# One place for every part and tile in each engine's order, in place of stage beginnings plus offsets

### What is the reference?

```python
# feed-forward, on LN(x), added with factor 0.5
x_prev = x shifted by one token
xr = mu_r * x + (1 - mu_r) * x_prev;  xk = mu_k * x + (1 - mu_k) * x_prev
out = sigmoid(xr @ W_r.T) * (square(relu(xk @ W_k.T)) @ W_v.T)

# attention, on LN(x); 16 heads of 16 channels, 40 offsets o: 0..32 and 48, 64, 96, 128, 192, 256, 384
for i, o in enumerate(OFFSETS):
    lg = (q . shift(k, o)) * inv * (1 + q . scale_embed[i]) + pos_bias[i]     # -1e30 where pos < o
p = softmax(logits over the offsets)
out = sum over i of p[i] * shift(v, o_i), times if_gain
return (out * sigmoid(x @ gate_w.T + gate_b)) @ out_w.T + out_b

x = x + 0.5 * ffn(LN(x));  x = x + attn(LN(x));  x = x + 0.5 * ffn(LN(x))
```

### What does the change do?

`STAGES` goes, and a table gives every part eight places, one for each tile. `place` reads it. All functions of the parts, their waits, tiles and sizes stay. Since `order`, `earlier` and `X_USE` are worked out from `place`, the orders on the five engines change, and with them the counts that some waits ask for. Lines of parts that the text doesn't speak of are left out.

```diff
-STAGES = (
-    ((0.000, 27.795, 88.607, 117.549, 167.770, 192.393, 225.184, 295.108),
-     {"f0_stats": 11.367, "f0_nrm": 42.534, "f0_norm": 66.884, "f0_T": 87.864, "f0_xT": 91.739, "f0_diff": 108.195,
-      "f0_mix": 146.233, "f0_kr": 200.609, "f0_act": 218.214, "f0_v": 231.480, "f0_end": 238.183}),
-    ((0.000, 31.496, 72.705, 116.326, 157.640, 196.299, 238.436, 278.909),
-     {"zero": 236.767, "a_stats": 270.981, "a_nrm": 281.625, "a_norm": 317.707, "a_T": 328.269, "ob": 328.685,
-      "a_xT": 342.422, "qk": 350.292, "q": 363.462, "k": 365.401, "vg": 374.858, "kbd": 378.138, "V": 380.146,
-      "scores": 381.073, "gate": 384.792, "ssb": 385.986, "vstore": 387.229, "sstore": 388.137, "near": 408.123,
-      "vload": 413.137, "vp": 459.083}),
-    ((0.000, 33.645, 76.557, 123.065, 156.412, 195.834, 241.615, 307.668),
-     {"prod": 371.779, "far": 386.731, "fsb": 395.802, "farT": 401.401, "flg": 410.166}),
-    ((0.000, 40.780, 84.211, 123.198, 162.385, 202.463, 247.163, 313.032),
-     {"mask": 383.592, "qs": 405.525, "mult": 410.588, "bias": 412.991, "mx": 419.031, "sub": 419.968, "exp": 428.978,
-      "sum": 433.681, "rcp": 445.663, "p": 448.310}),
-    ((0.000, 42.870, 83.456, 125.606, 161.337, 203.265, 288.255, 379.598),
-     {"pstore": 450.186, "fpv": 468.958, "ftok": 474.927, "pload": 478.646, "pv": 519.200, "at": 526.365,
-      "out": 539.344, "x_att": 543.823}),
-    ((0.000, 38.247, 90.197, 133.598, 218.386, 257.969, 344.929, 388.523),
-     {"f1_stats": 558.076, "f1_nrm": 598.242, "f1_norm": 601.095, "f1_T": 627.096, "f1_xT": 637.055,
-      "f1_diff": 651.478, "f1_mix": 655.932, "f1_kr": 722.990, "f1_act": 764.607, "f1_v": 767.925, "f1_end": 785.486,
-      "f1_store": 1613.208}),
-)
+PLACES = {
+    "f0_nrm": (-263.532, -36.697, 46.906, 91.133, 204.455, 210.773, 275.022, 308.270),
+    "f0_norm": (-113.195, -73.534, 42.295, 104.105, 150.066, 206.129, 275.728, 350.589),
...
+    "f0_diff": (81.421, 90.143, 186.814, 231.837, 281.347, 301.433, 308.517, 397.451),
+    "f0_kr": (106.885, 204.557, 252.500, 285.650, 341.272, 389.184, 424.081, 471.043),
+    "f0_act": (143.590, 184.370, 257.253, 300.017, 330.169, 413.891, 434.380, 489.261),
...
+    "f0_v": (224.100, 241.023, 312.632, 360.488, 363.483, 418.586, 460.991, 530.040),
+    "a_stats": (242.747, 278.762, 331.457, 358.763, 427.395, 442.381, 501.561, 556.355),
...
+    "sstore": (289.640, 452.258, 472.485, 510.145, 570.216, 597.635, 638.850, 675.098),
+    "a_nrm": (303.446, 308.130, 317.770, 415.846, 466.177, 482.720, 490.319, 596.980),
+    "prod": (309.687, 349.250, 457.083, 483.268, 558.819, 581.997, 630.054, 693.615),
...
+    "mask": (318.772, 367.922, 433.831),
+    "ob": (321.518, 407.283, 424.974, 509.181, 541.524, 589.278, 598.078, 608.621),
+    "q": (343.609, 374.091, 419.841, 460.728, 511.937, 544.347, 593.629, 639.336),
+    "k": (345.282, 380.151, 425.547, 461.377, 515.482, 560.440, 596.714, 652.836),
+    "qk": (346.084, 380.044, 413.532, 458.938, 495.515, 553.697, 603.202, 647.239),
+    "kbd": (350.239, 398.177, 446.753, 486.557, 536.365, 571.064, 632.732, 660.248),
+    "vg": (350.498, 401.744, 448.079, 487.057, 542.847, 573.011, 640.279, 662.841),
+    "ssb": (367.403, 413.841, 448.042, 502.345, 541.897, 586.011, 633.319, 677.521),
+    "gate": (369.344, 425.046, 454.120, 501.367, 541.609, 592.185, 642.823, 686.934),
+    "near": (374.164, 468.056, 473.003, 513.231, 589.307, 599.151, 653.263, 696.329),
...
+    "scores": (378.098, 408.401, 459.132, 512.041, 549.943, 584.668, 644.627, 666.228),
+    "far": (381.960, 422.081, 467.764, 509.545, 548.205, 577.769, 640.604, 699.491),
...
+    "V": (403.098, 412.217, 458.868, 499.648, 536.806, 576.325, 625.305, 654.605),
+    "mult": (404.069, 455.586, 494.873, 531.976, 567.714, 617.508, 650.834, 703.489),
...
+    "sub": (422.394, 481.895, 506.487, 547.511, 590.796, 635.572, 670.272, 729.674),
+    "sum": (424.150, 489.510, 513.049, 554.041, 595.542, 640.536, 685.208, 735.609),
...
+    "vstore": (439.685, 459.970, 504.947, 538.609, 588.411, 635.861, 656.186, 702.023),
+    "vload": (440.532, 469.039, 534.472, 552.458, 625.130, 654.344, 770.014, 838.019),
+    "p": (445.632, 491.668, 518.898, 562.400, 616.867, 650.454, 705.260, 756.370),
...
+    "pstore": (470.883, 507.432, 565.581, 589.942, 636.357, 668.120, 841.474, 863.072),
+    "ftok": (488.211, 507.196, 549.054, 613.159, 637.674, 680.079, 756.239, 914.358),
+    "pload": (504.885, 544.376, 589.636, 634.307, 664.321, 702.552, 850.769, 869.722),
+    "at": (511.052, 551.668, 599.634, 647.546, 719.024, 736.851, 815.502, 938.398),
+    "pv": (515.845, 554.232, 609.472, 661.414, 695.294, 731.880, 825.627, 941.947),
+    "x_att": (517.422, 580.227, 629.417, 687.331, 742.332, 797.930, 868.248, 1057.640),
+    "out": (535.227, 565.767, 634.396, 667.621, 739.784, 802.022, 835.876, 1006.096),
+    "f1_stats": (585.055, 633.577, 651.808, 694.252, 770.955, 884.875, 928.575, 1071.755),
...
+    "f1_kr": (728.936, 757.641, 874.862, 875.460, 1095.311, 1104.480, 1146.197, 1184.878),
...
+    "f1_v": (802.981, 833.346, 880.144, 969.241, 1126.827, 1139.003, 1202.870, 1274.267),
...
+}
 
 ONLY_FIRST = {"zero": 1, "mask": MASKED}
 
 
 def place(part, t):
 
-    for begins, parts in STAGES:
-        if part in parts:
-            return begins[t] + parts[part]
+    return PLACES[part][t]
 
 
 def order(*parts):
```

More of the change, by code:

```diff
@@ L63, in wait @@
         eng.wait_ge(sem, value)
-STAGES = (
[4 rows of a table removed]
-     {"zero": 236.767, "a_stats": 270.981, "a_nrm": 281.625, "a_norm": 317.707, "a_T": 328.269, "ob": 328.685,
-      "a_xT": 342.422, "qk": 350.292, "q": 363.462, "k": 365.401, "vg": 374.858, "kbd": 378.138, "V": 380.146,
-      "scores": 381.073, "gate": 384.792, "ssb": 385.986, "vstore": 387.229, "sstore": 388.137, "near": 408.123,
-      "vload": 413.137, "vp": 459.083}),
-    ((0.000, 33.645, 76.557, 123.065, 156.412, 195.834, 241.615, 307.668),
-     {"prod": 371.779, "far": 386.731, "fsb": 395.802, "farT": 401.401, "flg": 410.166}),
-    ((0.000, 40.780, 84.211, 123.198, 162.385, 202.463, 247.163, 313.032),
-     {"mask": 383.592, "qs": 405.525, "mult": 410.588, "bias": 412.991, "mx": 419.031, "sub": 419.968, "exp": 428.978,
-      "sum": 433.681, "rcp": 445.663, "p": 448.310}),
-    ((0.000, 42.870, 83.456, 125.606, 161.337, 203.265, 288.255, 379.598),
-     {"pstore": 450.186, "fpv": 468.958, "ftok": 474.927, "pload": 478.646, "pv": 519.200, "at": 526.365,
-      "out": 539.344, "x_att": 543.823}),
[4 rows of a table removed]
-)
+PLACES = {
[11 rows of a table added]
+    "a_stats": (242.747, 278.762, 331.457, 358.763, 427.395, 442.381, 501.561, 556.355),
+    "zero": (268.345,),
+    "sstore": (289.640, 452.258, 472.485, 510.145, 570.216, 597.635, 638.850, 675.098),
+    "a_nrm": (303.446, 308.130, 317.770, 415.846, 466.177, 482.720, 490.319, 596.980),
+    "prod": (309.687, 349.250, 457.083, 483.268, 558.819, 581.997, 630.054, 693.615),
+    "a_norm": (315.616, 340.476, 383.734, 433.500, 475.694, 512.151, 533.244, 576.911),
+    "a_T": (317.738, 375.286, 405.003, 446.083, 477.474, 518.655, 541.869, 602.194),
+    "a_xT": (318.351, 361.181, 407.535, 440.974, 495.079, 530.628, 539.872, 591.649),
+    "mask": (318.772, 367.922, 433.831),
[4 rows of a table added]
+    "kbd": (350.239, 398.177, 446.753, 486.557, 536.365, 571.064, 632.732, 660.248),
[3 more added lines that the diff above has]
+    "near": (374.164, 468.056, 473.003, 513.231, 589.307, 599.151, 653.263, 696.329),
+    "fsb": (375.807, 431.423, 473.453, 506.971, 541.132, 581.983, 637.224, 699.869),
+    "scores": (378.098, 408.401, 459.132, 512.041, 549.943, 584.668, 644.627, 666.228),
+    "far": (381.960, 422.081, 467.764, 509.545, 548.205, 577.769, 640.604, 699.491),
+    "qs": (393.689, 447.261, 487.948, 522.954, 563.915, 634.840, 648.914, 671.244),
+    "farT": (400.274, 444.854, 475.100, 518.765, 552.729, 619.135, 653.898, 708.649),
+    "flg": (402.784, 443.270, 496.653, 535.095, 543.271, 625.897, 663.544, 700.613),
+    "V": (403.098, 412.217, 458.868, 499.648, 536.806, 576.325, 625.305, 654.605),
+    "mult": (404.069, 455.586, 494.873, 531.976, 567.714, 617.508, 650.834, 703.489),
+    "bias": (407.729, 460.075, 502.835, 539.989, 570.550, 620.267, 652.127, 709.335),
+    "mx": (412.074, 463.837, 505.988, 543.220, 585.463, 633.883, 668.150, 727.474),
+    "sub": (422.394, 481.895, 506.487, 547.511, 590.796, 635.572, 670.272, 729.674),
+    "sum": (424.150, 489.510, 513.049, 554.041, 595.542, 640.536, 685.208, 735.609),
+    "exp": (434.242, 486.895, 533.909, 570.045, 592.288, 636.310, 689.100, 722.631),
+    "rcp": (435.335, 491.236, 515.525, 557.759, 607.422, 644.421, 697.324, 740.013),
+    "vstore": (439.685, 459.970, 504.947, 538.609, 588.411, 635.861, 656.186, 702.023),
+    "vload": (440.532, 469.039, 534.472, 552.458, 625.130, 654.344, 770.014, 838.019),
+    "p": (445.632, 491.668, 518.898, 562.400, 616.867, 650.454, 705.260, 756.370),
```

(5 more changed lines are left out.)

### What does the profiler show before the change?

The page is one execution under the profiler, slowest core; times in us unless marked ns, Lnnn a source line. Parts: engine busy times, 40 slices in busy tenths (PEclk is TensorE's granted clock), DMA queues, the critical chain, the costliest instruction groups (busy, mean ns, idle before and its releaser), DMA issues.

```text
span 200.4 us, 4438 instructions; the slowest of 8 cores (191.4 to 200.4 us)
## 1 busy us (share of the span) xinstructions
PE 169.3 (84%) x1626; PEld 128.7 (64%) x1626; DVE 151.1 (75%) x277; ACT 89.6 (45%) x233; POOL 115.4 (58%) x132
## 2 busy tenths in 40 slices
PE   7896891499893892599999999998598997999993
PEld 7685791388583581476766667576455673968881
DVE  5659945002879995794999989899988899897333
ACT  2545802749374590266456374445243151321620
POOL 8639607939376878238938948917935714712300
PEclk9999998569999998568888888888678888888888
DMA  4995630024134947776765874968265535401011
GB/s 71 238 276 179 189 115 25 9 108 113 46 121 120 122 123 169 91 172 160 95 185 154 100 215 121 166 144 165 34 193 146 64 107 73 140 1 55 1 54 52
DMA packets 48637, 23.59 MB, mean 118 GB/s; under 512 B 36808, under 2 KB 44584, under 8 KB 48616
## 3 DMA queue, kind: packets, MB, share of 16 engines
q1 hardware_dynamic: 48616, 23.31, 49.9%
HBM read 13.57 MB, written 9.73 MB: 116 GB/s over the span
## 4 chain that ended last, share of the span: by engine, by line
PE 32%; DVE 19%; DMA 18%; SPq 14%; issue 10%; ACT 4%; POOL 1%; DVEq 0%; POOLq 0%
DMA lg<-scores 9%; PE psK L780 4%; PE psV L887 4%; DMA ob<-out_bias 4%; DMA probabilities<-ex 3%; PE psK L768 3%; SPq L281 3%; PE psK L771 3%; SPq L293 3%; DVE xk L397 3%; PE psQ L786 3%; PE psQ L906 3%; DVE sm L473 3%; PE psS L835 2%; DVE ftok L491 2%
## 5 line engine op out<-in xcount | busy, mean ns | idle before, releaser
L559 POOL TENSOR_TENSOR prod<-kT,qT 128x512 f32<-128x512 f32 (+1 forms) x24 | 36.1, 1539 | 6.6 <-ACT qT L659 3.6
L491 DVE TENSOR_REDUCE ftok<-fpv 128x256 f32<-128x1792 f32 x8 | 27.2, 3403 | 0.0
L829 PE MATMUL psS<-kbd,qT 64*32 64x128 f32 x64 | 8.4, 337 | 21.0 <-DVE lg L442 14.2
L572 POOL TENSOR_TENSOR fpv<-Vm,ex 128x512 f32<-128x512 f32 x16 | 19.5, 1238 | 9.1 <-DVE ex L484 9.1
L525 POOL TENSOR_TENSOR f_rstd<-f_mv,mhalf 128x1 f32<-128x1 f32 x16 | 10.8, 672 | 19.6 <-DVE f_mv L378 19.5
L786 PEld LDWEIGHTS psQ<-a_xT,w 128*128 128x128 f32 x128 | 19.2, 237 | 4.2 <-issue 4.2
L406 DVE SCALAR_TENSOR_TENSOR rv<-th,psK 128x256 f32<-128x256 f32 x16 | 6.7, 416 | 19.7 <-PE psK L780 19.7
L786 PE MATMUL psQ<-a_xT,w 128*128 128x128 f32 x128 | 20.7, 329 | 0.6 <-DVE X L506 0.6
L619 ACT ACTIVATE f_xn<-X,f_shift,f_rstd 128x256 f32<-128x256 f32 x16 | 9.6, 602 | 23.2 <-POOL f_shift L527 23.2
L397 DVE SCALAR_TENSOR_TENSOR xk<-dx,muk,f_xT 128x128 f32<-128x128 f32 x32 | 14.2, 485 | 7.0 <-POOL dx L544 7.0
L780 PE MATMUL psK<-wv,ka 128*128 128x256 f32 x64 | 18.8, 421 | 0.7 <-ACT ka L637 0.5
(11 more groups left out here) (84 smaller groups left out, 381.1 us busy)
## 6 DMA issues: line engine op xcount, KB each, us to landing
scores<-ssb SPq DMA_DIRECT2D x8, 512.0 KB, 3.2
pk<-probabilities SPq DMA_DIRECT2D x24, 128.0 KB, 3.4
lg<-scores SPq DMA_DIRECT2D x8, 264.0 KB
probabilities<-ex SPq DMA_DIRECT2D x8, 264.0 KB, 6.0
Vm<-values SPq DMA_DIRECT2D x8, 256.0 KB, 4.0
w<-w_qkvg SPq DMA_DIRECT2D x1, 1024.0 KB, 8.3
probabilities<-pk SPq DMA_DIRECT2D x2, 512.0 KB
values<-V SPq DMA_DIRECT2D x8, 128.0 KB, 2.9
```

The source lines that it names most:

```text
L491: nc.vector.tensor_reduce(ftok[:, t % 2, :], fpv[:, :, :].rearrange("p o d -> p d o"), AX.X, ALU.add).then_inc(S["ftok"], 1)
L559: last = nc.gpsimd.tensor_tensor(prod[:, :, k:k + n, :], keys, qT[:, t % 2, :, :].unsqueeze(2) .to_broadcast([P, DC, n, P]), ALU.mult)
L572: last = nc.gpsimd.tensor_tensor(fpv[:, k:k + n, :].rearrange("p o (h d) -> p o h d", d=HD), src.rearrange("p o (h d) -> p o h d", d=HD), ...
L829: nc.tensor.matmul(psS[q_rows, r, col:col + half], q, flat(kbd[k_rows, 1 - t % 2, ch, P - SUB:P, :]), start=True, stop=True)
```

### What were the times without the change?

| what | before |
|---|---|
| median of 3 runs | 202.39 us (202.05 to 202.6) |
| profiled execution, span of its slowest core (core 5) | 200.4 us |
| spans of the 8 cores in it | 191.4 to 200.4 us |
| busy: TensorE / VectorE / GpSimd / ScalarE | 169.3 / 151.1 / 115.4 / 89.6 us |
| VectorE busy, by 20 us stretch from 0 to 180 us | 13.8, 9.9, 8.8, 17.7, 15.8, 19.1, 19.4, 17.9, 19.0 us |
| TensorE busy, by the same stretches | 16.2, 12.6, 19.0, 12.7, 17.5, 19.4, 19.2, 16.6, 18.9 us |
| granted TensorE clock, by the same stretches | 1.00, 0.83, 0.91, 0.96, 0.71, 0.81, 0.81, 0.76, 0.81 |

### What was predicted before the run?

The fill was taken to bound the kernel to about 50 us, VectorE to 167 us, then TensorE. Sum: 202.4 - 4.5 - 3.5 + 2 + 1 = 197.4 us, range 192 to 202.5.

### What happened to the run time?

Run time went down by 4.2%.

The kernel after takes 194.62 us in the median (192.3 to 195.83), the kernel before, beside it, 202.22 us. The ratio is 0.958, with a 95% interval of 0.948 to 0.968: 4.2% or about 8.5 us faster. The profile is of core 1, the slowest of its execution.

A forecast was written before the change was run, and what follows sets the result against it.

The forecast's parts named there:

- First gain, the fill: Up to about 50 us: ob behind both GpSimd parts, q and k before f0_norm; q at about 29.5 us, scores' trip 4.5 us sooner.
- the 12.6 us wait: VectorE's wait in the fill; f0_v of tile 4 ahead of scores and far should cut most; overlaps the scores' trip, not added.
- The wait for dx: A 4.8 us wait in the fill, forecast to go; no separate term in the sum.
- Second gain: SyncE: near of tile 2, loaded at 75.15 us behind pload of tile 0, now goes ahead; the 3.5 us wait goes.
- at of tile 0: Moved ahead of sum of tile 2, it may wait for pv of tile 0; a 2.2 us wait grows by about 2.
- TensorE's tail: The tail gets f1_v of tile 1, about 1 us more; ftok of tile 6 ahead of p of tile 7 nearly even.
- the strongest way to end slower: Earlier at and prod block VectorE and GpSimd in several tiles, 2 to 3 us each, eating both gains: 204 us.
- From there to 167 us VectorE is nearly always busy: From about 50 us, the second of three limits: VectorE busy 17.9 to 19.4 of each 20 us from 100 us on.
- no engine has less to do: Only order moves, so the change can win only idle time ahead of 167 us, some 28 us in sum.
- The other three terms: After the fill: SyncE's near of tile 2 -3.5 us, at of tile 0 +2, f1_v of tile 1 in TensorE's tail +1.

### Why was the prediction right, and where it was not?

The forecast was 197.4 us (192 to 202.5), faster; measured were 194.6 us. The direction and the main mechanism were right, several terms of the sum and the picture of the limit were not.

**The main cause** of the gain is the order of the fill, the stretch up to the first mult, and in it the way of the first tile's scores. Before, GpSimd reached the addition of the output bias (ob) of tile 0 at 23.5 us and waited 7.6 us for the late loads. Behind it stood the last tile's normalizer, which ScalarE's f0_norm of tile 7 needed, and behind that stood q of tile 0: q started at 34.17 us, after at 27.75 us. Every tile's scores wait for the mult of the tile before, so the start of this chain moves all that follows. In the means over the eight cores of the two profiled executions, the first mult starts at 50.8 us before and at 43.2 us after, while the first mult to the last takes 102.0 and 102.6 us and the rest 43.5 and 43.0 us: the whole gain lies ahead of the first mult. With only the new fill the kernel took 195.44 us, with only the rest of the new order 202.02 us, beside 201.56 us for the kernel before. With three places changed in the kernel before (two for ob, one for ssb ahead of gate) it took 195.24 us, and with ob, f0_norm and ssb put back in the new order 203.42 us, both beside 200.64 us for the kernel before.

**First gain, the fill, 4.5 us forecast: mechanism right, size too small.** The first mult came 7.6 us earlier as the mean of the cores (8.1 us from the slowest core before to the slowest after, 50.93 to 42.83 us). q itself was mis-sized by 2 us: forecast at 29.5, it started at 27.75 us, right behind its product from TensorE. And a second order was missed: on ScalarE gate of tile 0 stood ahead of ssb, the first step of the scores' way out to DRAM, and needs V from VectorE. Before, this held nothing: ssb started at 39.99 us and had waited for its scores. It came to count when q moved. With ob alone moved, ssb started at 34.8 us though the last matmul of its scores began at 31.1 us, and the kernel took 198.0 us (a gain of 1.75%); with ssb ahead of gate as well ssb started at 31.4 us and the gain was 3.2%.

**f0_v of tile 4, the 12.6 us wait: right.** VectorE's waits for it and its like fell from 14.2 to 2.4 us. They overlapped with the scores' trip and rightly stood in no sum: the kernel before with only ob and ssb moved left this part in its old place and took the time of the whole new fill. The wait for dx fell from 4.8 to 1.6 us.

**Second gain, the load of the scores (near) of tile 2 ahead of the probabilities' load (pload) of tile 0, 3.5 us forecast: hardly there.** The step from the second to the third mult shortened from 16.6 to 14.6 us on core 5, and that mult still waited 2.6 us for its scores (3.5 before). But in the new order with SyncE's old queue the step took 15.2 us, and near followed its store after 4.0 us with pload still ahead of it (6.9 us before, 4.3 us after). So at most 0.6 of the 2.0 us hangs on this pair. The new queue of SyncE also puts the load of moved values of tile 3 and the store of the probabilities of tile 2 right ahead of the scores' store of tile 4: on core 5 issuing that store took 2.67 us instead of 0.33, and the step to tile 4 took 17.0 us. With SyncE's old queue in the new order that step took 13.7 us and the kernel 192.33 us, no slower than after (194.62 us). The forecast followed one pair of SyncE's parts only.

**at of tile 0 (the gate times the weighted values, from TensorE) ahead of sum of tile 2, 2 us of loss forecast: it did not come.** On core 5 at of tile 0 started at 77.4 us, after ftok and with no wait, 15.5 us earlier than before (92.8): the load of the probabilities, on which it hangs, was issued at 63.8 instead of 71.9 us. TensorE's tail was forecast to lose 1 us; from the last mult to the end the cores took 43.0 us in the mean, before 43.5. GpSimd did wait longer ahead of prod (10.9 us in all, before 6.6) and of fpv (22.7, before 9.1), as the strongest way to end slower had it, but the stretch from the first mult to the last grew by 0.6 us only.

**The step that failed: "From there to 167 us VectorE is nearly always busy", read as its limit, with "no engine has less to do".** VectorE's busy time fell from 151.1 to 136.6 us with the same 277 instructions. From 80 to 100 us it had been busy for only 15.8 us before, and a busy stretch held instructions that were being held up: mix pairs of 0.61 us took 1.6 to 3.3 us when they fell beside GpSimd's long instructions. And the 14 us bought nothing between the first mult and the last: with the rest of the new order alone VectorE was busy for 136.8 us, with the fill alone for 150.4 us, and this stretch took 103 us in both, as the mean of the cores (with the long step of SyncE's new order in the former). After, the pace was that of the loop from mult over scores, ssb, store and load to the next mult, 14.2 us a tile, and of one long step that SyncE's new order adds to it. Before, the two limits lay close together. By the traces VectorE's lateness did cost time, in the step to the seventh mult above all (16.7 us in the mean, after 13.9), but TensorE also waited for mult ahead of its scores for 14.2 us in five pieces, core 5:

```profile
PE psS L829 <- DVE lg L442: 14.2, 5, 6.0
```

The range held the time, and in part by luck. The miss of 2.8 us is about what the fill's term was too small. The other three terms (-3.5, +2, +1) came to -0.5 us, and what was measured behind the first mult to +0.1 us, but not by their reasons: the gain was hardly there and the two losses didn't come, while a long step that went and a long step that came, both unforecast, nearly cancelled.

What stays open: the new order with SyncE's old queue gained 4.6% and the new fill alone 3.1%, with intervals that just touch. In one execution of each, the first mult to the last took 97.1 us with the former and 103.3 us with the latter. So the new places of TensorE, VectorE, ScalarE and GpSimd behind the fill may be worth about 1.5% where SyncE's queue doesn't spoil it. No run had them alone, and the 1.1% between the whole change and the fill alone lies within overlapping intervals.

### What carries over to other kernels?

With in-order engines, look first for a part that waits for a late load and whose result is needed much later: here the bias addition of tile 0 held a normalizer, a ScalarE part and so q of tile 0 for over 6 us, and two places cured it. When stages form a loop from tile to tile, ask what its first turn waits for, since all eight tiles move with it; and follow the whole loop on every engine, as the next part in line (gate ahead of ssb) was worth nearly as much again, though no wait showed it before the first was gone. An engine that is 95% busy need not be the only limit: compare the mean length of its instructions with the shortest. And when a whole table of orders changes, test the DMA queue's order apart from the engines': here it added a long step of its own, and with the old one put back the kernel was no slower.

### What did the runs show of the hardware?

VectorE instructions with two inputs in SBUF are held up by GpSimd's tensor_tensor beside them: a pair of mix instructions took 0.61 us alone, 1.94 and 2.63 us beside prod of tile 0 (with ob alone moved) and 3.29 us beside a later prod (with the new fill alone; each prod is three instructions, 4.3 to 4.5 us there). ftok, a reduction of one input, took 3.2 to 3.6 us throughout. The Trainium skill, "SBUF — State Buffer", section "Who interferes with whom", says that a DVE instruction with two SBUF inputs contends with a GpSimd instruction that reads SBUF, and that a tensor_reduce never does on trn2; by that rule, this case's traces agree.

An issue on SyncE's queue isn't of fixed length. In the three kernels with SyncE's new order behind the fill, the scores' store of tile 4 was issued 0.5 to 2.8 us behind a store of probabilities, and on all 24 cores its issue took 2.2 to 3.9 us. Where the same kind of store went out 3.3 us or more behind one, in all eight kernels, its issue took 0.3 to 0.8 us, once 1.2 us. That this distance is the reason, and not the loads that also stood just ahead, was not tested apart.
